# Attention block on one core: the large matmuls walk their columns from last to first

**Profiler page.** The page is one execution under the profiler, slowest core; times in us unless marked ns, Lnnn a source line. Parts: engine busy times, 40 slices in busy tenths (PEclk is TensorE's granted clock), DMA queues, the critical chain, the costliest instruction groups (busy, mean ns, idle before and its releaser), DMA issues.

```text
span 2143.8 us, 25779 instructions
## 1 busy us (share of the span) xinstructions
PE 2138.1 (100%) x9386; PEld 1756.0 (82%) x9386; DVE 1255.9 (59%) x1992; ACT 522.1 (24%) x713; POOL 32.9 (2%) x82
## 2 busy tenths in 40 slices
PE   9999999999999999999999999999999999999999
PEld 5888888888888888888888888888888888888887
DVE  8664665646656466564656646466464665646443
ACT  2322222222222122222222222222222222222221
POOL 1000000000000000000000000000000000000000
PEclk9999999999999999999999999999999999999999
DMA  4343342433424244242432424334243342423314
GB/s 147 97 130 108 96 136 85 138 99 116 129 80 137 95 133 138 65 137 94 133 123 80 132 93 135 111 93 133 87 131 109 95 137 84 138 98 118 112 56 137
DMA packets 140717, 240.87 MB, mean 112 GB/s; under 512 B 15664, under 2 KB 81200, under 8 KB 140592
## 3 DMA queue, kind: packets, MB, share of 16 engines
q1 hardware_dynamic: 139200, 236.00, 35.2%
q10 hardware_dynamic: 1392, 3.15, 0.4%
HBM read 138.42 MB, written 100.66 MB: 112 GB/s over the span
## 4 chain that ended last, share of the span: by engine, by line
PE 100%; DVE 0%; POOL 0%; issue 0%; DVEq 0%; POOLq 0%
PE ps_e L446 33%; PE ps_a L387 22%; PE ps_a L388 22%; PE ps_a L389 22%; PE ps_a L503 1%; PE ps_a L515 1%; PE ps_e L497 0%; PE ps_e L425 0%; PE ps_a L430 0%; DVE res L791 0%; POOL kdot L339 0%; DVE t_bias L742 0%; PE ps_e L424 0%; POOL eps L340 0%; DVEq L739 0%
## 5 line engine op out<-in xcount | busy, mean ns | idle before, releaser
L389 PE MATMUL ps_a<-pt_hi,v_lo 128*128 128x512 f32 x992 | 386.6, 390 | 0.0
L388 PE MATMUL ps_a<-pt_lo,v_hi 128*128 128x512 f32 x992 | 386.5, 390 | 0.0
L387 PE MATMUL ps_a<-pt_hi,v_hi 128*128 128x512 f32 x992 | 385.9, 389 | 0.0
L446 PE MATMUL ps_e<-xn_hi,u_hi 128*128 128x512 f32 x1024 | 319.0, 393 | 0.8 <-DVE t_bias L742 0.8
L446 PE MATMUL ps_e<-xn_hi,u_lo 128*128 128x512 f32 x1024 | 315.7, 389 | 0.0
L446 PE MATMUL ps_e<-xn_lo,u_hi 128*128 128x512 f32 x1024 | 315.6, 389 | 0.0
L567 ACT ACTIVATE pt_hi<-blocks_in 128x1024 fp32r<-128x1024 f32 x124 | 131.4, 1060 | 638.2 <-PE ps_a L389 415.7
L760 DVE TENSOR_REDUCE row_max<-ps_e 128x1 f32<-128x1024 f32 x128 | 156.5, 1223 | 197.7 <-PE ps_e L446 195.9
L791 DVE SCALAR_TENSOR_TENSOR res<-ps_a,o_bias,res 128x512 f32<-128x512 f32 x128 | 95.6, 748 | 240.8 <-PE ps_a L389 232.9
L562 ACT ACTIVATE prob<-ps_e,neg_shift 128x1024 f32<-128x1024 f32 x128 | 142.3, 1111 | 377.8 <-DVE neg_shift L762 377.7
L446 PEld LDWEIGHTS ps_e<-xn_lo,u_hi 128*128 128x128 f32 x1024 | 192.2, 188 | 40.7
(11 more groups left out here) (99 smaller groups left out, 2174.5 us busy)
## 6 DMA issues: line engine op xcount, KB each, us to landing
scratch<-blocks_out SPq DMA_DIRECT2D x512, 128.0 KB, 2.3
blocks_in<-scratch SPq DMA_DIRECT2D x128, 512.0 KB, 3.4
res<-x SPq DMA_DIRECT2D x128, 256.0 KB, 3.4
out<-res SPq DMA_DIRECT2D x128, 256.0 KB, 2.0
x_in<-x SPq DMA_DIRECT2D x60, 512.0 KB, 5.2
w_k<-wk ACTq DMA_DIRECT2D x4, 256.0 KB, 5.1
w_q<-wq SPq DMA_DIRECT2D x4, 256.0 KB, 5.8
x<-x ACTq DMA_DIRECT2D x2, 512.0 KB, 10.4
```

Source lines behind the costliest of these rows:

```text
L387: nc.tensor.matmul(acc, left_hi(k), right_hi(k), start=(k == 0), stop=False)
L388: nc.tensor.matmul(acc, left_hi(k), right_lo(k), start=False, stop=False)
L389: last = nc.tensor.matmul(acc, left_lo(k), right_hi(k), start=False, stop=(k == n - 1))
L446: last = nc.tensor.matmul(ps_e[:, t % 2, pix], left[:, k, tile], right[:, k, pix], start=start, stop=stop)
```

**Timings so far.**

| | before |
|---|---|
| time, median of two runs | 2144.44 us |
| span of the profiled execution | 2143.8 us |
| TensorE busy (PE), 9386 matmuls | 2138.1 us (100%) |
| weight loads busy (PEld) | 1756.0 us (82%) |
| VectorE busy (DVE) | 1255.9 us (59%) |
| ScalarE busy (ACT) | 522.1 us (24%) |
| data moved by DMA | 240.87 MB, mean 112 GB/s |

**Computes.**

```python
xn = group_norm(x, gn_gamma, gn_beta)
q = conv1x1(xn, wq, bq).reshape(B, C, H * W)
k = conv1x1(xn, wk, bk).reshape(B, C, H * W)
v = conv1x1(xn, wv, bv).reshape(B, C, H * W)
energy = jnp.einsum('bci,bcj->bij', q, k) * C ** (-0.5)
attn = jax.nn.softmax(energy, axis=-1)
out = jnp.einsum('bij,bcj->bci', attn, v).reshape(B, C, H, W)
out = conv1x1(out, wp, bp)
return out + x
```

**Patch.** A helper turns an access pattern of one row of columns around: it starts at the last column and steps by -1. It is applied to the moving operand and to the output bank of every matmul of `product` and `scores`. Column c of the output still comes from column c of the moving operand. The weights, the small matmuls (averages and column sums) and the products of the weights at the start are left alone.

```diff
+        def from_the_end(ap):
+
+            return bass.AP(ap.tensor, ap.offset + ap.shape[1] - 1, [list(ap.ap[0]), [-1, ap.shape[1]]])
+
...
-                    nc.tensor.matmul(acc, left_hi(k), right_hi(k), start=(k == 0), stop=False)
-                    nc.tensor.matmul(acc, left_hi(k), right_lo(k), start=False, stop=False)
-                    last = nc.tensor.matmul(acc, left_lo(k), right_hi(k), start=False, stop=(k == n - 1))
+                    nc.tensor.matmul(from_the_end(acc), left_hi(k), from_the_end(right_hi(k)),
+                                     start=(k == 0), stop=False)
+                    nc.tensor.matmul(from_the_end(acc), left_hi(k), from_the_end(right_lo(k)),
+                                     start=False, stop=False)
+                    last = nc.tensor.matmul(from_the_end(acc), left_lo(k), from_the_end(right_hi(k)),
+                                            start=False, stop=(k == n - 1))
...
-                            last = nc.tensor.matmul(ps_e[:, t % 2, pix], left[:, k, tile], right[:, k, pix],
-                                                    start=start, stop=stop)
+                            last = nc.tensor.matmul(from_the_end(ps_e[:, t % 2, pix]), left[:, k, tile],
+                                                    from_the_end(right[:, k, pix]), start=start, stop=stop)
```

**Outcome.** The kernel now needs 2.6% more time.

The changed kernel takes 2201.19 us (median of two runs, 2201.18 and 2201.2) against 2144.44 us. The ratio is 1.0264, with a 95% interval of 1.0234 to 1.0294: slower by 57 us.

What follows compares the result with a forecast made beforehand. The prediction took TensorE to bound the kernel end to end: 9216 matmuls at 226.7 ns make 2089 us, 97% of the span. Adding 0 ns to each gave 2144 us, with a range of 2140 to 4200 us.

Steps and rivals of the forecast that it cites:

- What bounds the kernel: Whole kernel: TensorE bounds it end to end, busy 2138.1 of 2143.8 us; the 9216 matmuls at 226.7 ns make 2089 us.
- Reading and writing keep their rate; the change is 0 ns times 9216: Large matmuls: likeliest case, a descending walk streams at the ascending rate, adding 0 ns each; within 2% had chance 0.56.
- The slower side, a pitch doubled to 450 ns and 4200 us: Large matmuls: descending columns handled singly, not in twos, 223 ns more each; slower by over 2% had chance 0.40.
- The comparison with the unsplit f32 matmuls: Line 503: unsplit f32 matmuls, 14.4 us for 32, cited as already taking the doubled pitch of some 450 ns.
- Both humps of the forecast: Whole time: one hump at an unchanged rate, 2144 us, the other at a doubled pitch, about 4200 us.

**Why the prediction was wrong.**

**What bounds the kernel: right.** TensorE sets the end, and each nanosecond of pitch (the time from the start of one matmul to that of the next) in the 9216 large matmuls counts in full: from the trace before to the one after, their starts lie 56.2 us further apart, and the span is 55.6 us longer.

**"Reading and writing keep their rate; the change is 0 ns times 9216": the failed step.** For writing the step was right: with the bank alone filled in descending order the kernel took 2145.57 us, ratio 1.0001 (0.9991 to 1.001). For reading it was wrong: with the operand alone read in descending order it took 2201.94 us, ratio 1.0264. The term put at 0 ns measured 6.67 ns in the scores, where 48 matmuls took 11.20 us instead of 10.88. The step took the pitch to depend on the number of columns alone. Ascending matmuls of 256, 384 and 512 columns start 120.0, 173.3 and 226.7 ns apart, 53.3 ns for every 128 columns at a granted clock of 1.00. So 512 columns account for 213.3 ns, and 13.3 ns of the pitch are something else, which the forecast left inside the rate. Whether descending makes the columns dearer or this rest isn't settled: with 256, 384 and 512 columns descending matmuls start 118.1, 177.8 and 233.3 ns apart, so neither a fixed addition nor one per column fits.

**The slower side, a pitch doubled to 450 ns and 4200 us: wrong.** The pitch rose by 3% and not to the double. The comparison with the unsplit f32 matmuls was rough as well: from the ninth on they start 429 ns apart, not 450. Both humps of the forecast missed, and the range held the time only because it was stretched across the empty space between them. The Trainium skill, "SBUF — State Buffer", section "Door 1: The DMA port swizzle", says that consecutive accesses within the same 16 bytes run at full bandwidth. The trace agrees: a walk in ascending groups of four columns, each group read backwards, cost 226.7 ns, as before. But a plain descending walk, which takes its columns from each 16 bytes in turn as well, cost 233.3 ns.

**The main cause.** The kernel before sat in a favourable arrangement that the change destroyed: moving operand and weights of a matmul both ascend in the program and start at the same place in 256 bytes. That such a layout exists, and is worth the whole loss, shows without any descending read. With two unused tensors of 32 bytes put between the buffers, and every read and write ascending, the kernel took 2200.29 us, ratio 1.0256 (1.0238 to 1.0273), and 48 score matmuls took 11.20 us, as in the changed kernel, against 10.88. There the score operand had not moved; only the weights had. Moving the weights by 256 bytes kept 226.7 ns, by 16, 32, 64 or 128 bytes gave 233 to 234. A descending operand read from its last column gave 233 to 234 ns at each of nine places of the weights. The two losses don't add up: descending with the weights also moved by 16 bytes took 233.5 ns, not 240. This is the ground for taking them as one loss; nothing else shows it. In short, most walks tried here cost about 233.3 ns, and 226.7 is what ascending ones got from the layout.

**What stays open.** Whether the direction loses the favourable 226.7 ns or only the place where a descending walk starts wasn't separated: from the last column it starts 252 bytes off, and no descending walk of the whole operand that starts at the same place in 256 bytes as its weights was run. How the chip comes to 226.7 ns wasn't shown either. It isn't a collision that shrinks with the load: with 64, 32 and one weight column, ascending rose to 230.1, 231.7 and 231.7 ns while descending stayed at 233.3. It isn't the relative place alone: both reads moved by 16 bytes gave 231.1 ns, both by 64 bytes 226.7. Nor is it fixed per matmul: descending cost 4.5 ns more at 384 columns and 1.9 less at 256. The Trainium skill, "SBUF — State Buffer", section "Who interferes with whom", lists TensorE's two read ports, for operand and weights, as independent. For the time of these float32r matmuls the runs show that the two places count together: the weights alone moved by 64 bytes gave 233.5 ns, both reads moved by 64 bytes 226.7 (in two different products). The measurement decides.

**What could have been seen before.** The trace before held an ascending stretch at 233.3 ns: in the second half of the last image's output, three matmuls took 0.70 us. There the operand is a spare buffer that does not start at the same place in 256 bytes as the weights. The same columns on the same engine at two pitches meant that something other than the column count was priced in.

**What to carry to other kernels.**

Split the pitch of a saturated TensorE into what more columns add and the rest, and ask of every change what it does to both; here 6.1 ns on each of 9216 matmuls were 2.6%. Before blaming a new access order, run the old order with the buffers moved by a few bytes: if the time moves as well, it is layout. In float32r products with weights loaded for every matmul, try starting both operands at the same place in 256 bytes (with both moved by 16 bytes it wasn't enough: 231.1 ns), and add small tensors ahead of matmul buffers only with a look at the pitch.

**What the runs showed of the hardware that was not expected.**

- 64 bytes of unused buffers per partition cost 55 us of 2145 (ratio 1.0256).
- Matmuls of 512 columns have several mean pitches, each held over whole stretches (226.7, 228.9, 231.1, 233.3 and 235.6 ns). Not all of them are even: with the weights moved by 128 bytes, times of about 229 and 237 ns alternate, and with the operand moved by 64 bytes 226, 229 and 232 ns come round in turn. A stretch can need some matmuls to settle: in the trace before, each run of output products starts with nine at 231 ns on average before it falls to 226.7.
- Loading fewer weight columns made ascending matmuls of 512 columns slower: 226.7 ns with 128 weight columns, 230.1 with 64, 231.7 with 32 and with one.
- The Trainium skill, "TensorE: Matmul & The Clock Gate", section "Wait — 56ns, not 53.3ns?", has a fixed 2.5 ns beside the stream for warm bf16 matmuls. The float32r matmuls here, by the 53.3 ns for 128 ascending columns at a granted clock of 1.00, show 13.3 ns in the favourable layout and 20.0 ns with the weights moved by 16 bytes.
